# One instruction for the row statistics of two slabs, with their numbers taken in turn

## The chip, the cores and the metric

The kernel runs on one core of a Trainium2 chip. The metric is the device time of one execution in microseconds; the profile shows one execution, from the first instruction to the last, and the time of that execution is given beside it.

The engines are TensorE (PE, matrix products; PEld is its loading of weights), VectorE (DVE), ScalarE (ACT), GpSimd (POOL) and SyncE (SP, which issues most transfers). Each works through its own instructions in order; they meet through semaphores.

## The reference, cut to what matters

A graph has 100,000 nodes with 96 numbers each and 50,000 edges, sorted by target. Three layers follow each other, and a row norm (mean and variance over the 96 numbers of a row) stands in front of the first, behind each of the first two, and in front of the third.

```
h = relu(layernorm(x))
x = x + L0(h):                      # twice, with W0/b0/g0/be0 and W1/b1/g1/be1:
    h = h @ W;  h = segment_sum(h[src] * norm, dst) + b     # self loops included
    h = tanh(h)
    h = (h - mean(h)) * rsqrt(var(h) + 1e-5) * g + be
h = relu(layernorm(x))
x = x + relu(relu((h + segment_sum(relu(h[src] + edge_attr), dst)) @ W1 + b1) @ W2 + b2)
```

## The kernel before, in words

The nodes are cut into 98 blocks of 1,024 rows: 128 partitions, and on each partition 8 slabs of 96 numbers. A row is thus one slab on one partition, and the slabs of a tile lie 384 bytes apart (96 numbers of 4 bytes), or 392 where two more columns belong to a row.

After a preparation (degrees, tables of indices) the kernel has four stages.

- *Row norms.* For each block DVE takes the statistics; ACT and POOL scale the rows (ACT lines 1079 and 1082, POOL line 716), and SP stores them in a table in memory.
- *Layer 0 and layer 1.* POOL gathers rows of the table for the edges (line 702). ACT and DVE split them in two parts (lines 1137 and 912), DVE writes one-hot tiles (line 938), PE adds the edges to their targets with them (line 1263) and multiplies by the weights (line 1279), ACT takes the tanh (line 1104). DVE takes row statistics of the result (tile `y_f`), and ACT applies them. Layer 0 also shifts x on DVE (line 980). In layer 1 DVE multiplies by a gain (line 1002), POOL adds x (line 689), and DVE takes the statistics of that sum as well (tile `stat_b`, from `rows_f`).
- *Layer 2.* Messages and two products, without row statistics. DVE adds the edge attributes to the gathered rows at line 1022.

The statistics are taken in `moments`, line 873: one instruction for each slab, 8 for each block. Its six results are the count, the mean and the sum of squared differences of the numbers at even places, and the same for those at odd places. `inverse_root` puts the two halves together (lines 820 to 834) and takes the reciprocal root of the variance with three steps of Newton's method (lines 839 to 861). It works on a batch of four blocks, 32 columns at a time, so that its instructions are small.

These small instructions are not issued in one go. `small0`, `small1` and `small2` are generators that stop behind each instruction; they wait in the queue `waiting`, and `tick()` issues one instruction of the first of them. `moments` calls `tick()` between the slabs, `one_hots` behind each one-hot tile, and some others behind their work. So a small instruction stands between two long ones, and the one that depends on it comes later. `small0` ends in the scales and shifts that ACT and POOL wait for (lines 887 and 891), `small1` of layer 0 in lines 958 to 966, of layer 1 in line 955, `small2` in line 972. `rest()` issues all that is left.

The tiles `stat_a` and `stat_b` exist twice and are used by batches in turn. `small0` and `small1` wait with their first instruction until ACT has applied the scales of the batch before the last (line 885 and the like).

Of the kernel before, what the change touches and what calls it, by code (L numbers as in the profile page):

```python
# [163 lines left out]
def gnn_kernel(nc, x, src, dst, edge_attr, w0, b0, g0, be0, w1, b1, g1, be1, mw1, mb1, mw2, mb2, out):  # L164
# [3 lines left out]
    ALU = mybir.AluOpType  # L168
# [4 lines left out]
    N, D = x.shape  # L173
    E = src.shape[0]
    P, S = 128, 8
# [13 lines left out]
    EPS = 1e-5  # L189
# [5 lines left out]
    COLS4 = 4 * S  # L195
# [69 lines left out]
    with ctx:  # L265
# [29 lines left out]
        with fast:  # L295
# [9 lines left out]
            ds2 = sb("ds2", [P, COLS, 2])  # L305
            starts = sb("starts", [1, SUPERS], i32)
            x_f = sbs("x_f", X_RING, [P, S, D])
            stat_a, stat_b = sbs("stat_a", 2, [P, COLS4, 6]), sbs("stat_b", 2, [P, COLS4, 6])
            mean_a, scale_a, shift_a, var_a, rstd_a, mean_b, var_c = (
                sbs(n, 2, [P, COLS4]) for n in ("mean_a", "scale_a", "shift_a", "var_a", "rstd_a", "mean_b", "var_c"))  # L310
            diff_f, sum_f, diff2_f, neg_f, square_f, gap_f = (
                sb(n, [P, COLS4]) for n in ("diff_f", "sum_f", "diff2_f", "neg_f", "square_f", "gap_f"))
            guess_f, power_f = sb("guess_f", [P, COLS4], i32), sbs("power_f", 3, [P, COLS4], i32)
            hot = sbs("hot", HOTS, [P, S * P], f32r)
            got_f = sbs("got_f", QUADS, [P, 4 * (D + 3)])
# [488 lines left out]
        def fast_vector(dve, step):  # L804
# [9 lines left out]
                while waiting:  # L814
                    tick()

            def inverse_root(st, at, mean2_t, var_t, to, c):

                dve.wait_ge(v_step, at)
                dve.tensor_tensor(diff_f[:, 0:c], st[:, 0:c, 1], st[:, 0:c, 4], ALU.subtract).then_inc(v_step, 1)  # L820
                at = step.up()
                yield True
                dve.tensor_tensor(mean2_t[:, 0:c], st[:, 0:c, 1], st[:, 0:c, 4], ALU.add)
                yield True
                dve.scalar_tensor_tensor(out=sum_f[:, 0:c], in0=st[:, 0:c, 2], scalar=EPS * D, in1=st[:, 0:c, 5],
                                         op0=ALU.add, op1=ALU.add)
                yield True
                dve.wait_ge(v_step, at)
                dve.scalar_tensor_tensor(out=diff2_f[:, 0:c], in0=diff_f[:, 0:c], scalar=0.25, in1=diff_f[:, 0:c],
                                         op0=ALU.mult, op1=ALU.mult).then_inc(v_step, 1)  # L830
                at = step.up()
                yield True
                dve.wait_ge(v_step, at)
                dve.scalar_tensor_tensor(out=var_t[:, 0:c], in0=sum_f[:, 0:c], scalar=1.0 / D,
                                         in1=diff2_f[:, 0:c], op0=ALU.mult, op1=ALU.add).then_inc(v_step, 1)
                at = step.up()
                yield True
                dve.wait_ge(v_step, at)
                dve.tensor_scalar(guess_f[:, 0:c], var_t[:, 0:c].bitcast(i32), 1, None, ALU.logical_shift_right)
                yield True  # L840
                dve.tensor_scalar(neg_f[:, 0:c], var_t[:, 0:c], -0.5, None, ALU.mult).then_inc(v_step, 1)
                at = step.up()
                yield True
                dve.wait_ge(v_step, at)
                dve.tensor_scalar(power_f[0][:, 0:c], guess_f[:, 0:c], -1.0, float(ROOT_GUESS), ALU.mult, ALU.add
                                  ).then_inc(v_step, 1)
                at = step.up()
                for k in range(3):
                    y = power_f[k][:, 0:c].bitcast(fp32)
                    end = to if k == 2 else power_f[k + 1][:, 0:c].bitcast(fp32)  # L850
                    yield True
                    dve.wait_ge(v_step, at)
                    dve.tensor_tensor(square_f[:, 0:c], y, y, ALU.mult).then_inc(v_step, 1)
                    at = step.up()
                    yield True
                    dve.wait_ge(v_step, at)
                    dve.tensor_tensor(gap_f[:, 0:c], square_f[:, 0:c], neg_f[:, 0:c], ALU.mult).then_inc(v_step, 1)
                    at = step.up()
                    yield True
                    dve.wait_ge(v_step, at)  # L860
                    dve.scalar_tensor_tensor(out=end, in0=gap_f[:, 0:c], scalar=1.5, in1=y, op0=ALU.add, op1=ALU.mult
                                             ).then_inc(v_step, 1)
                    at = step.up()
                yield True
                dve.wait_ge(v_step, at)

            def batch_free(stage, n):
                if stored_before(stage, n):
                    dve.wait_ge(stored[n % 3], stored_before(stage, n))

            def moments(st, i, tile):
                for s in range(S):
                    last = dve.bn_stats(st[:, i % 4 * S + s, :], tile[:, s, :])  # L873
                    if s < S - 1:
                        tick()
                if ends_batch(i):
                    last.then_inc(v_step, 1)
                    return step.up()
                return None

            def small0(n, at):
                c, j = batch_cols(n), n % 2
                cols = slice(4 * n * S, 4 * n * S + c)
                if n >= 2:
                    dve.wait_ge(applied, 4 * n - 4)
                yield from inverse_root(stat_a[j], at, mean_a[j], var_a[j], rstd_a[j][:, 0:c], c)
                dve.tensor_tensor(scale_a[j][:, 0:c], rstd_a[j][:, 0:c], ds2[:, cols, 0], ALU.mult).then_inc(v_step, 1)
                at = step.up()
                yield True
                dve.wait_ge(v_step, at)  # L890
                dve.scalar_tensor_tensor(out=shift_a[j][:, 0:c], in0=mean_a[j][:, 0:c], scalar=-0.5,
                                         in1=scale_a[j][:, 0:c], op0=ALU.mult, op1=ALU.mult).then_inc(scales_done, 1)
                yield True
                batch_free(0, n)
                dve.tensor_copy(batch_rows(n, D + 1)[:, 0:c, D], ds2[:, cols, 1]).then_inc(cols_done, 1)

            for i in range(BLOCKS):
                k, n = i % len(x0_f), i // 4
                dve.wait_ge(x0_in[k], 16 * (i // len(x0_f) + 1))
                at = moments(stat_a[n % 2], i, x0_f[k])  # L900
                if at:
                    waiting.append(small0(n, at))
            rest()
# [38 lines left out]
            def small1(layer, n, at):  # L942

                c, j = batch_cols(n), n % 2
                cols = slice(4 * n * S, 4 * n * S + c)
                if n >= 2:
                    if layer == 0:
                        dve.wait_ge(applied, BLOCKS + 4 * n - 4)
                    else:
                        dve.wait_ge(normed_f, 4 * n - 4)  # L950
                else:
                    dve.wait_ge(applied, (layer + 1) * BLOCKS)
                yield from inverse_root(stat_a[j], at, mean_a[j], var_a[j], rstd_a[j][:, 0:c], c)
                if layer == 1:
                    dve.scalar_tensor_tensor(out=shift_a[j][:, 0:c], in0=mean_a[j][:, 0:c], scalar=-0.5,
                                             in1=rstd_a[j][:, 0:c], op0=ALU.mult, op1=ALU.mult).then_inc(scales_done, 1)
                    return
                dve.tensor_tensor(scale_a[j][:, 0:c], rstd_a[j][:, 0:c], ds2[:, cols, 0], ALU.mult  # L958
                                  ).then_inc(scales_done, 1)
                yield True  # L960
                batch_free(1, n)
                dve.wait_ge(scales_done, (layer + 1) * BATCHES + n + 1)
                dve.scalar_tensor_tensor(out=batch_rows(n, D + 3)[:, 0:c, D], in0=mean_a[j][:, 0:c], scalar=0.5,
                                         in1=scale_a[j][:, 0:c], op0=ALU.mult, op1=ALU.mult)
                yield True
                dve.tensor_copy(batch_rows(n, D + 3)[:, 0:c, D + 1:D + 3], ds2[:, cols, :]).then_inc(cols_done, 1)

            def small2(n, at):
                c, j = batch_cols(n), n % 2
                rows_n = batch_rows(n, D + 2)  # L970
                yield from inverse_root(stat_b[j], at, mean_b[j], var_c[j], rows_n[:, 0:c, D + 1], c)
                dve.scalar_tensor_tensor(out=rows_n[:, 0:c, D], in0=mean_b[j][:, 0:c], scalar=-0.5,
                                         in1=rows_n[:, 0:c, D + 1], op0=ALU.mult, op1=ALU.mult).then_inc(cols_done, 1)

            def shift_x(i):
                k = i % X_RING
# [1144 lines left out]
```

## Time and profile before

| | us |
|---|---|
| median of three runs | 2889.8 |
| lowest and highest of them | 2885.09, 2891.92 |
| the profiled execution | 2884.79 |
| span of the profile | 2883.0 |

Over the whole span PE is busy 73% of the time, DVE 81%, ACT 70% and POOL 62%. The mean granted clock of TensorE is 0.899 of its full speed. Busy time is the time in which an instruction of the engine is under way; one that waits for a shared way to memory counts as busy. Instructions of an engine overlap a little: the next starts before the last has written its results, so that the time from one start to the next is shorter than the duration.

### The profile page before, as it was taken

How to read it: one execution, taken by the hardware profiler on the slowest of the kernel's cores; microseconds unless marked ns; L12 is line 12 of the kernel's file. 1: busy time of each engine (PE TensorE's matmuls, PEld its weight loads, DVE VectorE, ACT ScalarE, POOL GpSimd, SP SyncE). 2: the span in 40 equal slices, each digit the busy share in tenths (PEclk: the TensorE clock that was granted, in tenths of full speed). 3: DMA queues.
4: the chain of work that ended last, by engine and by line, in shares of the span. 5: the costliest groups of instructions: out<-in, count | busy, mean ns of one | idle time of the engine just before them, and what ended most of it. 6: DMA issues, size and time to landing. Idle time of an engine off the chain costs nothing.

```text
span 2883.0 us, 53972 instructions
## 1 busy us (share of the span) xinstructions
PE 2100.9 (73%) x15433; PEld 1879.5 (65%) x15433; DVE 2332.1 (81%) x8137; ACT 2016.7 (70%) x5708; POOL 1785.3 (62%) x2717
## 2 busy tenths in 40 slices
PE   0200028999999886577777777788289999999988
PEld 0100028888889876467667676677168888887877
DVE  4999848888889784499999799899868787777665
ACT  0039966888888594476666566667488999988766
POOL 4025667777777726787676765664377776765540
PEclk9999999999999887778888788878589999999879
DMA  0059957888888665245544455444356665655443
GB/s 14 1 216 383 370 199 239 280 278 279 277 286 283 206 241 168 78 148 157 157 150 145 144 158 157 125 150 138 123 143 179 181 177 171 173 166 158 142 116 104
DMA packets 262164, 523.50 MB, mean 182 GB/s; under 512 B 101225, under 2 KB 102260, under 8 KB 261864
## 3 DMA queue, kind: packets, MB, share of 16 engines
q1 hardware_dynamic: 217325, 451.15, 45.9%
q0 software_dynamic: 43680, 68.58, 11.0%
q8 instruction: 132, 2.16, 0.3%
q14 instruction: 168, 1.38, 0.2%
q10 hardware_dynamic: 859, 0.23, 0.0%
HBM read 324.98 MB, written 194.81 MB: 180 GB/s over the span
## 4 chain that ended last, share of the span: by engine, by line
PE 37%; DVE 28%; POOL 13%; ACT 12%; issue 6%; DMA 3%; SPq 1%; POOLq 0%; ACTq 0%; DVEq 0%
PE ps L1263 17%; POOL got_f_ L702 12%; DVE hot_ L938 7%; ACT rows_f_ L1079 6%; PE ps L1298 6%; PE ps L1308 5%; PE ps L1248 4%; DVE stat_b_ L873 4%; PE ps L1279 3%; DVE stat_a_ L873 3%; DMA got_f_<-table,src_of 3%; DVE hot_p_ L767 2%; DVE y_f_ L1002 2%; DVE low_f_ L912 2%; ACT rows_f_ L1116 1%
## 5 line engine op out<-in xcount | busy, mean ns | idle before, releaser
L702 POOL DMA_INDIRECT got_f_<-table,src_of x1365 | 1448.7, 1061 | 703.7 <-issue 369.4
L1263 PE MATMUL ps<-hot_,high_f_ 128*96 128x304 f32 (+46 forms) x3750 | 1020.7, 309 | 303.5 <-DVE hot_ L938 300.7
L1263 PE MATMUL ps<-hot_,low_f_ 128*96 128x304 f32 (+46 forms) x3750 | 991.2, 303 | 0.0
L1263 PEld LDWEIGHTS ps<-hot_,high_f_ 128*96 128x96 f32 (+1 forms) x3750 | 684.0, 182 | 381.7 <-issue 215.7
L938 DVE TENSOR_SCALAR hot_<-node_at,dst_of 128x368 fp32r<-128x368 f32 (+33 forms) x1875 | 837.7, 486 | 37.8 <-PE ps L1263 36.1
L1263 PEld LDWEIGHTS ps<-hot_,low_f_ 128*96 128x96 f32 (+1 forms) x3750 | 687.1, 183 | 32.4 <-issue 0.2
L1104 ACT ACTIVATE y_f_<-ps,ds 128x96 f32<-128x96 f32 x1568 | 386.5, 372 | 247.8 <-POOL rows_f_ L689 174.0
L1092 ACT COPY z_f_<-ps 97x1024 f32<-97x1024 f32 (+2 forms) x294 | 300.5, 1022 | 193.7 <-PE ps L1263 192.9
L1248 PE MATMUL ps<-ident_f,in_f_ 128*97 128x128 f32 (+1 forms) x1568 | 223.3, 290 | 265.5 <-DMA in_f_<-table 265.5
L873 DVE BATCH_NORM_STATS2 stat_a_<-y_f_ 128x6 f32<-128x96 f32 x1952 | 383.9, 242 | 2.9 <-ACT y_f_ L1104 2.9
L1248 PEld LDWEIGHTS ps<-ident_f,in_f_ 128*97 128x97 f32 (+1 forms) x1568 | 195.8, 179 | 265.8 <-DMA in_f_<-table 265.8
L1125 ACT ACTIVATE y_f_<-y_f_,shift_a_,rstd_a_ 128x96 f32<-128x96 f32 x784 | 293.0, 505 | 0.0
L1170 ACT ACTIVATE x_f_<-in_f_ 128x96 f32<-128x96 f32 x784 | 290.8, 459 | 0.0
L912 DVE TENSOR_TENSOR low_f_<-got_f_,high_f_ 128x388 fp32r<-128x388 f32 (+7 forms) x252 | 133.0, 528 | 160.7 <-ACT high_f_ L1137 160.3
L1137 ACT CAST high_f_<-got_f_ 128x388 fp32r<-128x388 f32 (+7 forms) x252 | 123.2, 511 | 174.4 <-DMA got_f_<-table,src_of 159.7
L1308 PEld LDWEIGHTS ps<-mw2a_f,rows_f_ 97*128 97x128 f32 x1568 | 192.8, 194 | 51.5 <-issue 51.5
L1116 ACT ACTIVATE rows_f_<-y_f_,scale_a_ 128x96 f32<-128x96 f32 x784 | 223.1, 435 | 0.2 <-DVE scale_a_ L958 0.2
L689 POOL TENSOR_TENSOR rows_f_<-y_f_,x_f_ 128x768 f32<-128x768 f32 x98 | 177.1, 1823 | 73.5 <-DVE y_f_ L1002 72.6
L1279 PE MATMUL ps<-w1a_f,z_f_ 99*128 99x96 f32 x1568 | 218.4, 298 | 0.0
L873 DVE BATCH_NORM_STATS2 stat_b_<-rows_f_ 128x6 f32<-128x96 f32 x784 | 152.9, 242 | 78.9 <-POOL rows_f_ L689 78.9
L1279 PEld LDWEIGHTS ps<-w1a_f,z_f_ 99*128 99x128 f32 x1568 | 206.4, 212 | 0.0
L1279 PE MATMUL ps<-w0a_f,z_f_ 97*128 97x96 f32 x1568 | 202.7, 285 | 0.0
(117 smaller groups left out, 2816.3 us busy)
## 6 DMA issues: line engine op xcount, KB each, us to landing
x_f_<-in_x SPq DMA_DIRECT2D x146, 384.0 KB, 5.4
table<-rows_f_ SPq DMA_DIRECT2D x98, 396.0 KB
in_f_<-table SPq DMA_DIRECT2D x98, 396.0 KB
table<-rows_f_ SPq DMA_DIRECT2D x98, 392.0 KB
in_f_<-table SPq DMA_DIRECT2D x98, 392.0 KB
table<-rows_f_ SPq DMA_DIRECT2D x98, 388.0 KB
in_f_<-table SPq DMA_DIRECT2D x98, 388.0 KB
skip<-x_f_ SPq DMA_DIRECT2D x97, 384.0 KB, 3.5
```

Source lines behind the costliest of these rows:

```text
L702: pool.indirect_dma_start(out=got_f[g][:, u * w:(u + 1) * w], out_offset=None, in_=table[:, :], in_offset=bass.IndirectOffsetOnAxis(ap=src ...
L873: last = dve.bn_stats(st[:, i % 4 * S + s, :], tile[:, s, :])
L938: dve.tensor_scalar(hot_view(slot, pw), node_at[:, :, 0:pw], float(b * BLOCK + p0 * S), dst_of[:, c:c + 1], ALU.add, ALU.is_equal).then_in ...
L1092: act.copy(z_f[i % 2][0:w, :].rearrange("p (h c) -> p h c", h=2), ps[done % 2][0:w, :, :]).then_inc(evicted, 1)
L1104: last = act.activation(y_f[i % Y_RING][:, s, :], ps[2 + i % 2][:, s // 4, k:k + D], ACT.Tanh, scale=ds2[:, i * S + s, 0:1])
L1116: last = act.activation(to[:, s, 0:D], y[:, s, :], ACT.Copy, scale=scale_a[n % 2][:, c:c + 1])
L1125: last = act.activation(y[:, s, :], y[:, s, :], ACT.Identity, bias=shift_a[n % 2][:, c:c + 1], scale=rstd_a[n % 2][:, c:c + 1])
L1170: last = act.activation(x_f[i % X_RING][:, s, :], own[:, s, 0:D], ACT.Relu, bias=own[:, s, D:D + 1], scale=own[:, s, D + 1:D + 2])
L1248: last = pe.matmul(acc[0:w, s // 4, k:k + P], own[:, s, 0:w], ident_f[:, :], start=s % 4 == 0, stop=False, is_transpose=True, skip_group_c ...
L1263: last = pe.matmul(acc[0:w, h, :].rearrange("m (s p) -> m s p", p=P)[:, :, p0:p0 + pw], part[:, u * wide_w:u * wide_w + w], hot_view(slot, ...
L1279: last = pe.matmul(to[:, s // 4, s % 4 * D:(s % 4 + 1) * D], z_f[i % 2][0:w, s * P:(s + 1) * P], (w0a_f, w1a_f)[layer][:, :], start=True, ...
L1308: last = pe.matmul(ps[3][:, s // 4, s % 4 * D:(s % 4 + 1) * D], hid_f[i % 2][:, s * P:(s + 1) * P], mw2a_f[:, :], start=True, stop=True)
```

## The change

One statistics instruction takes two slabs. Its input is a view of two neighbouring slabs in which the slab is the innermost dimension: number 0 of the first slab, number 0 of the second, number 1 of the first, and so on. The numbers at even places are then one row and those at odd places the next, and the six results are two complete sets of three. The statistics tiles hold three numbers for each row.

With that the halves need no joining. Lines 820, 823, 825 and 829 go, and line 834 becomes a `tensor_scalar` on the sum of squared differences. The readers of the mean take it from the statistics tile with a factor of -1 or 1 in place of -0.5 or 0.5. As the mean is now read late from a tile that is used again, `moments` waits in front of a new batch for the last reader of that tile (`mean_read`). In the row norms two calls of `tick()` are added behind each block's statistics.

```diff
-            stat_a, stat_b = sbs("stat_a", 2, [P, COLS4, 6]), sbs("stat_b", 2, [P, COLS4, 6])
+            stat_a, stat_b = sbs("stat_a", 2, [P, COLS4, 3]), sbs("stat_b", 2, [P, COLS4, 3])
...
-            def inverse_root(st, at, mean2_t, var_t, to, c):
+            def inverse_root(st, at, var_t, to, c):
 
                 dve.wait_ge(v_step, at)
-                dve.tensor_tensor(diff_f[:, 0:c], st[:, 0:c, 1], st[:, 0:c, 4], ALU.subtract).then_inc(v_step, 1)
-                at = step.up()
-                yield True
-                dve.tensor_tensor(mean2_t[:, 0:c], st[:, 0:c, 1], st[:, 0:c, 4], ALU.add)
-                yield True
-                dve.scalar_tensor_tensor(out=sum_f[:, 0:c], in0=st[:, 0:c, 2], scalar=EPS * D, in1=st[:, 0:c, 5],
-                                         op0=ALU.add, op1=ALU.add)
-                yield True
-                dve.wait_ge(v_step, at)
-                dve.scalar_tensor_tensor(out=diff2_f[:, 0:c], in0=diff_f[:, 0:c], scalar=0.25, in1=diff_f[:, 0:c],
-                                         op0=ALU.mult, op1=ALU.mult).then_inc(v_step, 1)
-                at = step.up()
-                yield True
-                dve.wait_ge(v_step, at)
-                dve.scalar_tensor_tensor(out=var_t[:, 0:c], in0=sum_f[:, 0:c], scalar=1.0 / D,
-                                         in1=diff2_f[:, 0:c], op0=ALU.mult, op1=ALU.add).then_inc(v_step, 1)
+                dve.tensor_scalar(var_t[:, 0:c], st[:, 0:c, 2], 1.0 / D, EPS, ALU.mult, ALU.add).then_inc(v_step, 1)
                 at = step.up()
...
             def moments(st, i, tile):
-                for s in range(S):
-                    last = dve.bn_stats(st[:, i % 4 * S + s, :], tile[:, s, :])
-                    if s < S - 1:
+                if i % 4 == 0 and id(st) in mean_read:
+                    dve.wait_ge(*mean_read[id(st)])
+                for s in range(0, S, 2):
+                    c = i % 4 * S + s
+                    last = dve.bn_stats(st[:, c:c + 2, :].rearrange("p c k -> p (c k)"),
+                                        tile[:, s:s + 2, :].rearrange("p c d -> p d c"))
+                    if s < S - 2:
                         tick()
...
-                dve.scalar_tensor_tensor(out=shift_a[j][:, 0:c], in0=mean_a[j][:, 0:c], scalar=-0.5,
+                dve.scalar_tensor_tensor(out=shift_a[j][:, 0:c], in0=stat_a[j][:, 0:c, 1], scalar=-1.0,
                                          in1=scale_a[j][:, 0:c], op0=ALU.mult, op1=ALU.mult).then_inc(scales_done, 1)
+                mean_read[id(stat_a[j])] = scales_done, n + 1
...
                 at = moments(stat_a[n % 2], i, x0_f[k])
+                tick()
+                tick()
                 if at:
                     waiting.append(small0(n, at))
```

The other readers of the mean (lines 955, 963 and 972) change in the same way.

## Rows read from the trace of the kernel before

**Rows 1.** Busy time by stage (stretch: length, engines with instructions, PEclk, DMA, GB/s).

```profile
core 0: us, PE busy (x) PEld busy (x) DVE busy (x) ACT busy (x) POOL busy (x), PEclk, DMA share, GB/s
176.00:398.00 222.00, 0.00 (x0) 0.00 (x0) 189.50 (x1284) 208.04 (x588) 123.80 (x294) 1.00 0.92 347
398.00:1088.00 690.00, 607.84 (x4852) 573.53 (x4852) 563.32 (x2133) 535.75 (x1793) 495.99 (x455) 0.93 0.79 260
1222.00:2072.00 850.00, 625.34 (x4181) 573.46 (x4179) 793.76 (x3011) 554.96 (x1631) 549.64 (x453) 0.80 0.47 145
2072.00:2883.00 811.00, 756.22 (x5244) 630.01 (x5244) 591.88 (x1263) 660.32 (x1533) 478.42 (x456) 0.94 0.54 156
```

**Rows 2.** Waits of DVE, 176 to 398 us (us in total, times, longest).

```profile
DVE diff_f L820 <- ACT rows_f_ L1082: 19.8, 19, 3.2
```

**Rows 3.** Groups of POOL, 430 to 1030 us (busy, mean ns, idle before and releasers).

```profile
L702 POOL DMA_INDIRECT got_f_<-table,src_of x430 | 470.1, 1093 | 131.1 <-issue 118.6 <-PE ps L1263 12.5
```

**Rows 4.** Waits of DVE, 430 to 1030 us.

```profile
DVE low_f_ L912 <- ACT high_f_ L1137: 89.0, 52, 4.0
```

**Rows 5.** Waits of DVE, 1222 to 2072 us.

```profile
DVE stat_b_ L873 <- POOL rows_f_ L689: 48.6, 8, 9.2
```

**Rows 6.** Timeline of DVE in layer 1, 1531 to 1541 us (start, duration).

```profile
1531.76 0.20 DVE L823 TENSOR_TENSOR mean_a_<-stat_a_ 128x32 f32<-128x32 f32 x1
1531.87 0.25 DVE L873 BATCH_NORM_STATS2 stat_b_<-rows_f_ 128x6 f32<-128x96 f32 x1
...
1532.33 0.17 DVE L829 SCALAR_TENSOR_TENSOR diff_f<-diff_f 128x32 f32<-128x32 f32 x1
1532.42 0.25 DVE L873 BATCH_NORM_STATS2 stat_b_<-rows_f_ 128x6 f32<-128x96 f32 x1
...
1533.34 2.27 DVE L845 TENSOR_SCALAR power_f_<-guess_f 128x32 int32<-128x32 int32 x1
...
1539.61 0.56 DVE L873 BATCH_NORM_STATS2 stat_a_<-y_f_ 128x6 f32<-128x96 f32 x3
```

**Rows 7.** Groups of DVE by shape, whole span: message addition over 96 and 192 numbers.

```profile
L1022 DVE TENSOR_TENSOR got_f_<-got_f_,attr_f_ 128x96 f32<-128x96 f32 x10 | 2.6, 258 | 2.5 <-ACT got_f_ L1158 2.5
...
L1022 DVE TENSOR_TENSOR got_f_<-got_f_,attr_f_ 128x192 f32<-128x192 f32 x5 | 1.8, 359 | 2.5 <-ACT got_f_ L1158 2.5
```

**Rows 8.** Single lines of DVE, layer 0 and layer 1 (shortest/median/longest, ns).

```profile
L825 DVE SCALAR_TENSOR_TENSOR sum_f<-stat_a_ x25: 179/205/211, 458.2 to 1075.9; 128x32 f32<-128x32 f32 x24, 128x16 f32<-128x16 f32 x1
...
L829 DVE SCALAR_TENSOR_TENSOR diff_f<-diff_f x25: 169/180/230, 458.7 to 1076.0; 128x32 f32<-128x32 f32 x24, 128x16 f32<-128x16 f32 x1
...
L972 DVE SCALAR_TENSOR_TENSOR rows_f_<-mean_b_,rows_f_ x25: 190/197/1654, 1258.6 to 2082.9; 128x32 f32<-128x32 f32 x24, 128x16 f32<-128x16 f32 x1
...
L955 DVE SCALAR_TENSOR_TENSOR shift_a_<-mean_a_,rstd_a_ x25: 164/172/229, 1151.3 to 2049.8; 128x32 f32<-128x32 f32 x24, 128x16 f32<-128x16 f32 x1
```

**Rows 9.** Timeline of DVE in layer 0 around line 963.

```profile
885.22 0.21 DVE L963 SCALAR_TENSOR_TENSOR rows_f_<-mean_a_,scale_a_ 128x32 f32<-128x32 f32 x1
885.32 0.25 DVE L873 BATCH_NORM_STATS2 stat_a_<-y_f_ 128x6 f32<-128x96 f32 x1
```

**Rows 10.** Busy time of lines 820, 823, 825, 829 (in this order), 1222 to 2072.

```profile
1222.00:2072.00 850.00, 14.03 (x46) 0.80 0.47 145
...
1222.00:2072.00 850.00, 19.34 (x46) 0.80 0.47 145
...
1222.00:2072.00 850.00, 19.57 (x46) 0.80 0.47 145
...
1222.00:2072.00 850.00, 11.81 (x46) 0.80 0.47 145
```

**Rows 11.** Timeline of DVE at the end of layer 0, where nothing stands between.

```profile
1076.94 0.17 DVE L853 TENSOR_TENSOR square_f<-power_f_ 128x16 f32<-128x16 f32 x1
1077.15 0.17 DVE L857 TENSOR_TENSOR gap_f<-square_f,neg_f 128x16 f32<-128x16 f32 x1
```

**Rows 12.** Busy time of line 873, 1222 to 2072 us.

```profile
1222.00:2072.00 850.00, 285.47 (x1447) 0.80 0.47 145
```

More of the change, by code:

```diff
@@ L307, in gnn_kernel @@
             x_f = sbs("x_f", X_RING, [P, S, D])
-            stat_a, stat_b = sbs("stat_a", 2, [P, COLS4, 6]), sbs("stat_b", 2, [P, COLS4, 6])
[L309 to L312, printed above, removed]
+            stat_a, stat_b = sbs("stat_a", 2, [P, COLS4, 3]), sbs("stat_b", 2, [P, COLS4, 3])
+            scale_a, shift_a, var_a, rstd_a, var_c = (
+                sbs(n, 2, [P, COLS4]) for n in ("scale_a", "shift_a", "var_a", "rstd_a", "var_c"))
+            neg_f, square_f, gap_f = (sb(n, [P, COLS4]) for n in ("neg_f", "square_f", "gap_f"))
             guess_f, power_f = sb("guess_f", [P, COLS4], i32), sbs("power_f", 3, [P, COLS4], i32)
@@ L869, in batch_free @@
                     dve.wait_ge(stored[n % 3], stored_before(stage, n))
+            mean_read = {}
             def moments(st, i, tile):
-                for s in range(S):
-                    last = dve.bn_stats(st[:, i % 4 * S + s, :], tile[:, s, :])
-                    if s < S - 1:
+                if i % 4 == 0 and id(st) in mean_read:
[5 more added lines that the diff above has]
+                    if s < S - 2:
                         tick()
@@ L885, in small0 @@
                     dve.wait_ge(applied, 4 * n - 4)
-                yield from inverse_root(stat_a[j], at, mean_a[j], var_a[j], rstd_a[j][:, 0:c], c)
+                yield from inverse_root(stat_a[j], at, var_a[j], rstd_a[j][:, 0:c], c)
                 dve.tensor_tensor(scale_a[j][:, 0:c], rstd_a[j][:, 0:c], ds2[:, cols, 0], ALU.mult).then_inc(v_step, 1)
@@ L952, in small1 @@
                     dve.wait_ge(applied, (layer + 1) * BLOCKS)
-                yield from inverse_root(stat_a[j], at, mean_a[j], var_a[j], rstd_a[j][:, 0:c], c)
+                yield from inverse_root(stat_a[j], at, var_a[j], rstd_a[j][:, 0:c], c)
                 if layer == 1:
-                    dve.scalar_tensor_tensor(out=shift_a[j][:, 0:c], in0=mean_a[j][:, 0:c], scalar=-0.5,
+                    dve.scalar_tensor_tensor(out=shift_a[j][:, 0:c], in0=stat_a[j][:, 0:c, 1], scalar=-1.0,
                                              in1=rstd_a[j][:, 0:c], op0=ALU.mult, op1=ALU.mult).then_inc(scales_done, 1)
+                    mean_read[id(stat_a[j])] = scales_done, 2 * BATCHES + n + 1
                     return
@@ L962, in small1 @@
                 dve.wait_ge(scales_done, (layer + 1) * BATCHES + n + 1)
-                dve.scalar_tensor_tensor(out=batch_rows(n, D + 3)[:, 0:c, D], in0=mean_a[j][:, 0:c], scalar=0.5,
-                                         in1=scale_a[j][:, 0:c], op0=ALU.mult, op1=ALU.mult)
+                dve.scalar_tensor_tensor(out=batch_rows(n, D + 3)[:, 0:c, D], in0=stat_a[j][:, 0:c, 1], scalar=1.0,
+                                         in1=scale_a[j][:, 0:c], op0=ALU.mult, op1=ALU.mult).then_inc(v_step, 1)
+                mean_read[id(stat_a[j])] = v_step, step.up()
                 yield True
@@ L970, in small2 @@
                 rows_n = batch_rows(n, D + 2)
-                yield from inverse_root(stat_b[j], at, mean_b[j], var_c[j], rows_n[:, 0:c, D + 1], c)
-                dve.scalar_tensor_tensor(out=rows_n[:, 0:c, D], in0=mean_b[j][:, 0:c], scalar=-0.5,
+                yield from inverse_root(stat_b[j], at, var_c[j], rows_n[:, 0:c, D + 1], c)
+                dve.scalar_tensor_tensor(out=rows_n[:, 0:c, D], in0=stat_b[j][:, 0:c, 1], scalar=-1.0,
                                          in1=rows_n[:, 0:c, D + 1], op0=ALU.mult, op1=ALU.mult).then_inc(cols_done, 1)
+                mean_read[id(stat_b[j])] = cols_done, 2 * BATCHES + n + 1
             def shift_x(i):
```

## The prediction

> **What bounds the kernel now.** I read the page first: VectorE (DVE) is the busiest engine, but only on average, so the next view is the busy time of each stage [rows 1]. The kernel has four stages behind its preparation, and DVE's part differs in each. The stage of row norms runs from 176 to 398 us, layer 0 to 1088, layer 1 to 2072 (its first 134 us are a start with idle engines and are not in the rows), layer 2 to the end.
>
> In the row norms ScalarE (ACT) is busy 208 of 222 us. Its own rhythm is 208.04 / 98 = 2.12 us a block. DVE is busy 189.5 us and waits 19.8 us for ACT [rows 2]. So ACT sets the pace, and DVE has some 20 us to give.
>
> In layer 0 the queue of gathers on GpSimd (POOL) sets the pace. 430 gathers are busy 470 us, and 131 us pass between them, mostly plain issue: 601 us for a window of 600 [rows 3]. DVE waits 89 us there for rows that POOL has not yet brought [rows 4].
>
> In layer 1 DVE is the bound: 793.8 of 850 us busy [rows 1], 48.6 of the rest a wait for POOL's addition [rows 5]. Layer 2 has no row statistics. So the change is worth what it does to DVE in layer 1, and in the row norms only once DVE passes ACT.
>
> **The change, part by part.** *The statistics.* 3,136 instructions over 96 numbers become 1,568 over 192. Three statistics in a row take 0.56 us with 0.24 for the last, so they start (0.56 - 0.24) / 2 = 0.16 us apart [rows 6]; a pair costs 0.32 us now. What twice the length costs when the numbers lie side by side is shown by the message addition: 359 ns for 192 against 258 ns for 96, so 0.10 us more [rows 7], 1.05 ns a number. If order were free, the new instruction would cost 0.16 + 0.10 = 0.26 us, and a pair would gain 0.06.
>
> But its numbers don't lie side by side. Each read is 384 bytes away from the one before it, there and back. No such statistic is in the trace, so I bound it by the small instructions that read with a stride. Lines 823 and 825 read numbers that lie 24 bytes apart in the statistics tiles; line 829 reads packed ones, 32 numbers each time. In the timeline, line 823 holds the engine 0.11 us until the next start, line 829 holds it 0.09 [rows 6]. That is 0.02 us for 32 numbers, so at least 0.12 us for 192. By duration, line 825 has a median of 205 ns and line 829 of 180; line 972, which reads 392 bytes apart, has 197 against 172 for line 955, which doesn't [rows 8]. That is 25 ns for 32, or 0.15 us for 192. Lines 972 and 955 differ in their writes too. A write with such a stride alone keeps the next start at 0.10 us (line 963 [rows 9]), no later than a packed one's 0.09 by more than a step of the view, so the cost is the reads'. The upper end is that every number costs a second turn of 1.05 ns, 0.20 us. The first few reads of an instruction may hide in its fixed part, which would make 32 numbers look cheaper for each number than 192. So I take 0.18 us, between the strided row's 0.15 and the full second turn. The new instruction then costs 0.26 + 0.18 = 0.44 us, and a pair loses 0.12. Ends: it loses 0.06 (with 0.12) to 0.14 (with 0.20).
>
> The Trainium skill speaks against the change here too: Advanced Engine Details and Errata, Memory Cachelines, says that SBUF is read in lines of 16 bytes, that at least two hits on a line are needed to hide its latency, and that a new line for each access costs extra. The strided rows agree with it [rows 6, 8]; it gives no price. By it, reads that alternate between two lines pay each time, as in the sum below; were reads priced by their number alone, the time would be the first rival's.
>
> *The small instructions.* Each batch of four blocks loses lines 820, 823, 825 and 829 from its chain; line 834 becomes one of another form. Undisturbed they hold DVE about 0.12 + 0.12 + 0.12 + 0.09 = 0.45 us [rows 6]. In layer 1 they are busy 14.0 + 19.3 + 19.6 + 11.8 = 64.8 us for 46 batches [rows 10], because POOL's addition holds them up now and then (such a stall is line 845 with 2.27 us [rows 6]). Of the 184 durations some 0.08 us each lies under the next instruction: 50 us of engine time at most, 46 x 0.45 = 21 at least. I take 30: POOL's additions stay, and what stalls now at line 823 will stall at the next instruction of that kind; only what the longer statistics cover goes.
>
> *Steps of the chain.* The statistics of a block now give three turns to the waiting small work in place of seven. In the row norms two turns are added behind them: 5 a block, for 16 steps, so 3.2 blocks where 20 steps took 2.9 of 7 each. ACT waits for the scales at line 891, but has the batch before to work on for 4 x 2.12 = 8.5 us, which covers this. The two turns that follow each other are dependent: alone, line 853 to line 857 is 0.21 us [rows 11] where it is 0.09 between other work, so about three times 0.12 us a batch is new. In layers 0 and 1 the one-hot tiles give turns as well, so nothing starves.
>
> *The new waits.* Before a statistics tile is overwritten, DVE waits for its own last reader of two batches ago. Behind it stand the next statistics, and behind them everything on DVE; but that reader was issued on the same engine about 0.8 of a block earlier, so I price it at nothing. No transfer is added, and no queue is passed.
>
> **The sum.** *Layer 1:* the window has 1,447 statistics [rows 12], 723 pairs: 723 x 0.12 = 87 us more, 30 less for small work, and 10 of the 56 us in which DVE idles now are taken up: +47. Ends: 43 - 50 = -7, and 101 - 21 = +80. *Row norms:* 392 pairs add 47, the small work gives back 24.5 x 0.45 = 11, the dependent turns cost 24.5 x 0.36 = 9: 45, of which 20 fill DVE's wait for ACT. DVE passes ACT: +25, ends +2 and +33. *Layer 0:* 47 - 11 = 36 us of work stand against 89 us of waiting for gathers. Only the end of the layer, behind the last gather, can show it: +5, ends 0 and +20. Together +77 (-5 to +133). The profiled execution took 2884.8 us, so 2962; it lies 5 us below the median of the runs shown (2889.8). I give 2960.
>
> **Rivals.** *The order is free (faster, 0.20).* If both lines that the reads alternate between stay at hand, a pair gains 0.06. What decides it is one number: an instruction under 0.32 us. For it: each line is read four times in a row of turns, which no row above does. Against it: every strided read in the rows pays. Layer 1 then loses 43 + 30 = 73 us of DVE work, of which some 13 come back, since POOL's gathers and additions are the next in line with 550 busy us; the row norms stay with ACT and layer 0 with the gathers. That gives 2885 - 60 = 2825. The Trainium skill (VectorE: DVE Perf Modes, Rules for kernel authors) advises fewer instructions, and by that rule alone it would go this way; the fixed part that it saves is there in the trace [rows 6, 7].
>
> *The price is small (within 0.2%, 0.07).* At 0.12 us for the stride, layer 1 is about even if the stalls vanish too, and the row norms gain only 2: 2880 to 2895.
>
> *The turns starve ACT (slower still, part of the slower case).* If the scales came over 8.5 us behind their statistics, ACT would stand in every batch; one more block of lag, 2.5 us for 24 batches, would be +60 in the row norms alone, 3020. The covered margin speaks against it.
>
> **How the numbers follow.** A measurement of this kernel tells about 0.2% (6 us) from no change. Slower: 0.73, from the strided rows; same 0.07; faster 0.20. The slower case's own range is 2905 to 3015. To hold eight in ten, the range reaches down over part of the free-order case: 2840 to 3010.
>
> **What would show it.** In the changed profile: the mean of the statistics and the start-to-start time of several in a row (0.44 us by me, 0.26 by the first rival); DVE no longer waiting for ACT in the row norms, and ACT waiting for line 891's successor; layer 0 as long as before; layer 1 longer by about 50 us with DVE as full as now. I am wrong if the new statistics start less than 0.32 us apart, if the stalls by POOL shrink by more than 50 us, or if layer 0 grows by more than its margin allows.

## The result, and the profile after

The changed kernel takes 2837.9 us (median of four runs, 2833.7 to 2842.3) against 2887.5 us of the kernel before on the same chip: a ratio of 0.983, with an interval from 0.981 to 0.985. I had forecast 2960 us, 73 us slower; it is 50 us faster. It is the rival in which the order of the reads is free.

The profiled execution after took 2833.7 us with a span of 2831.7. The first view is the busy time by stage, the answer to [rows 1]:

```profile
core 0: us, PE busy (x) PEld busy (x) DVE busy (x) ACT busy (x) POOL busy (x), PEclk, DMA share, GB/s
176.00:397.00 221.00, 0.00 (x0) 0.00 (x0) 157.79 (x792) 208.06 (x588) 121.21 (x294) 1.00 0.92 349
397.00:1075.00 678.00, 605.88 (x4852) 576.53 (x4852) 531.04 (x1641) 535.42 (x1793) 486.86 (x455) 0.94 0.80 264
1209.00:2027.00 818.00, 616.54 (x4180) 572.28 (x4178) 728.78 (x2109) 553.21 (x1631) 561.76 (x453) 0.80 0.49 151
2027.00:2832.00 805.00, 753.41 (x5244) 627.48 (x5244) 588.17 (x1237) 660.09 (x1533) 477.33 (x455) 0.94 0.55 157
```

DVE lost work in every stage that has statistics. The row norms stay as long as they were (221 us, 222 before), because ScalarE sets their pace. Layer 0 is 12 us shorter, the part of layer 1 in the window 32, and its start as long as before (134 us). Layer 2, which the change doesn't touch, is 6 us shorter in this pair of profiles.

Next, the price of the instruction. These are a stretch of DVE's timeline in layer 1 (start, duration) and its groups by shape over the whole span:

```profile
1504.91 1.15 DVE L862 BATCH_NORM_STATS2 stat_a_<-y_f_ 128x6 f32<-128x192 f32 x4
1505.97 0.94 DVE L998 TENSOR_TENSOR y_f_<-y_f_,gain_f 128x768 f32<-128x768 f32 x1
1506.83 0.17 DVE L819 TENSOR_SCALAR var_a_<-stat_a_ 128x32 f32<-128x32 f32 x1
...
1510.02 2.31 DVE L845 SCALAR_TENSOR_TENSOR power_f_<-gap_f,power_f_ 128x32 f32<-128x32 f32 x1
```

```profile
L862 DVE BATCH_NORM_STATS2 stat_a_<-y_f_ 128x6 f32<-128x192 f32 x976 | 307.5, 351 | 4.0 <-ACT y_f_ L1100 4.0
L862 DVE BATCH_NORM_STATS2 stat_b_<-rows_f_ 128x6 f32<-128x192 f32 x392 | 121.7, 346 | 96.5 <-POOL rows_f_ L688 96.5
```

Four statistics hold the engine from 1504.91 to 1505.97, 0.265 us each. That is the 0.26 that I had worked out for reads that lie side by side [rows 7], and not the 0.44 that I took. The stall at 1510.02 is of the kind that [rows 6] show; it is still there. It ends with an addition of GpSimd, the first line below. Where several additions follow each other a stall is longer: the other two lines give the shortest, median and longest time of one small instruction of layer 1, in the kernel before (three additions in a row) and in the changed one (two).

```profile
1510.45 1.82 POOL L688 TENSOR_TENSOR rows_f_<-y_f_,x_f_ 128x768 f32<-128x768 f32 x1
...
L861 DVE SCALAR_TENSOR_TENSOR rstd_a_<-gap_f,power_f_ x23: 164/171/5969, 1244.8 to 2049.6; 128x32 f32<-128x32 f32 x22, 128x16 f32<-128x16 f32 x1
...
L845 DVE SCALAR_TENSOR_TENSOR rows_f_<-gap_f,power_f_ x23: 189/204/4230, 1244.9 to 2017.9; 128x32 f32<-128x32 f32 x23
```

Last, the waits: of DVE in the row norms, of DVE in layer 1, and the gathers of layer 0 from 430 to 1020 us, the answers to [rows 2], [rows 5] and [rows 3].

```profile
DVE var_a_ L819 <- ACT rows_f_ L1078: 47.3, 23, 3.8
```

```profile
DVE stat_b_ L862 <- POOL rows_f_ L688: 67.2, 11, 10.1
DVE low_f_ L905 <- ACT high_f_ L1133: 13.1, 12, 2.3
DVE hot_ L931 <- PE ps L1259: 8.3, 23, 0.9
```

```profile
L701 POOL DMA_INDIRECT got_f_<-table,src_of x429 | 459.8, 1072 | 130.7 <-issue 120.7 <-PE ps L1259 10.1
```

In the row norms DVE waits 47 us for ScalarE where it waited 20: all that it saves is waited away. In the window of layer 1 it is busy 794 - 729 = 65 us less and waits 89 us where it idled 56: about half of the saving arrives. In layer 0 the gathers still follow each other with little but issue between them (121 of 131 us), but one takes 1,072 ns on average instead of 1,093.

### The profile page after: what moved, and what is told of

Its sections match the earlier page's. It is cut to its first block, busy times and chain, and to the rows that moved or that the text cites. A ratio compares the mean times of both kernels' runs of the same rounds, so it can differ in the third digit from the quotient of the medians.

```text
span 2831.7 us, 52100 instructions
## 1 busy us (share of the span) xinstructions
PE 2087.9 (74%) x15433; PEld 1879.5 (66%) x15433; DVE 2197.3 (78%) x6169; ACT 2014.4 (71%) x5708; POOL 1784.3 (63%) x2717
## 4 chain that ended last, share of the span: by engine, by line
PE 42%; DVE 21%; ACT 14%; POOL 13%; issue 6%; DMA 3%; SPq 1%; POOLq 0%; ACTq 0%; DVEq 0%
PE ps L1259 20%; POOL got_f_ L701 12%; ACT rows_f_ L1075 6%; PE ps L1294 6%; PE ps L1304 6%; DVE hot_ L931 6%; PE ps L1244 5%; PE ps L1275 5%; DVE stat_b_ L862 2%; DMA got_f_<-table,src_of 2%; DVE hot_p_ L766 2%; DVE stat_a_ L862 2%; DVE y_f_ L998 2%; ACT y_f_ L1100 1%; DVE low_f_ L905 1%
## 5 line engine op out<-in xcount | busy, mean ns | idle before, releaser
L862 DVE BATCH_NORM_STATS2 stat_a_<-y_f_ 128x6 f32<-128x192 f32 x976 | 307.5, 351 | 4.0 <-ACT y_f_ L1100 4.0
L862 DVE BATCH_NORM_STATS2 stat_b_<-rows_f_ 128x6 f32<-128x192 f32 x392 | 121.7, 346 | 96.5 <-POOL rows_f_ L688 96.5
```

The source lines that it names most:

```text
L862: last = dve.bn_stats(st[:, c:c + 2, :].rearrange("p c k -> p (c k)"), tile[:, s:s + 2, :].rearrange("p c d -> p d c"))
```

## The experiments

My theory behind the result: two rows in turn are read at full speed. It left open why the strided small instructions of [rows 6] and [rows 8] do pay. The rivals were a surcharge that is fixed for each instruction, and one that only two strided inputs cause.

### Packed order

```diff
-                                        tile[:, s:s + 2, :].rearrange("p c d -> p d c"))
+                                        tile[:, s:s + 2, :])
```

> The changed kernel, but each statistics instruction reads its two slabs one behind the other, packed, in place of in turn (its results then mix the two rows; the count of instructions and numbers is the same). If the order of the reads is free for this instruction, it takes the time of the changed kernel, 2838 us within 6, and 0.26 us from start to start. If the order still costs something that the mean hides, as my prediction had it, it is faster: for each 0.01 us of price some 7 us in layer 1, so below 2830.

Measured: 2840.5 us (ratio 0.985, 0.983 to 0.987). The order of the two rows costs nothing that the kernel's time can show. By the mean duration it costs 5 ns at most: the statistics of `y_f` take 346 ns here where the changed kernel's take 351, those of `rows_f` 345 where they take 346.

```profile
L862 DVE BATCH_NORM_STATS2 stat_a_<-y_f_ 128x6 f32<-128x192 f32 x976 | 302.1, 346 | 4.1 <-ACT y_f_ L1100 4.1
```

### Test instructions with strides

Behind DVE's last work stand rows of four equal instructions, which read `rows_f` and write to `got_f`; nothing uses the results. The loops `for t in ...` that make four of each are left out here and in the next section.

```diff
+            by6 = far[:, 0:1152].rearrange("p (n k) -> p n k", k=6)
+            by16 = far[:, 0:3072].rearrange("p (n k) -> p n k", k=16)
...
+                dve.bn_stats(t[:, 0:6], far[:, 0:192])
+                dve.bn_stats(t[:, 6:12], far[:, 0:192].rearrange("p (c d) -> p d c", c=2))
+                dve.bn_stats(t[:, 12:18], by6[:, :, 0])
+                dve.bn_stats(t[:, 18:24], by16[:, :, 0])
+                dve.bn_stats(t[:, 24:30], far[:, 0:32])
+                dve.bn_stats(t[:, 30:36], by6[:, 0:32, 0])
+                dve.tensor_tensor(t[:, 36:228], far[:, 0:192], far[:, 192:384], ALU.add)
+                dve.tensor_tensor(t[:, 0:192], by6[:, :, 0], far[:, 192:384], ALU.add)
+                dve.tensor_tensor(t[:, 0:192], by6[:, :, 0], by6[:, :, 3], ALU.add)
...
```

> The changed kernel with a row of test instructions on DVE behind its last work, four of each kind: statistics over 192 and 32 numbers that are packed, in turn from two rows, 24 bytes apart and 64 bytes apart, and additions over 192, 96 and 32 numbers with no, one or two inputs 24 bytes apart. Theory 1, the surcharge of strided small instructions is fixed for each instruction: about 0.02 us for 32, 96 and 192 numbers alike, and statistics start 0.26 us apart in every order. Theory 2, each read of a line that is not at hand costs, and two lines in turn stay at hand: in turn 0.26 us, but 24 and 64 bytes apart 0.38 to 0.46 us for 192, and the additions lose 0.12 to 0.20 us. Theory 3, the surcharge comes from two inputs that are both strided: one strided input is free, two cost in proportion to the count.

The timeline of DVE. Lines 1056 to 1066 are the first to the sixth instruction of the diff, lines 1068 to 1072 the three additions; line 1074 adds with both inputs 64 bytes apart. The time from one row's start to the next is four instructions.

```profile
2833.86 1.14 DVE L1056 BATCH_NORM_STATS2 got_f_<-rows_f_ 128x6 f32<-128x192 f32 x4
2834.91 1.13 DVE L1058 BATCH_NORM_STATS2 got_f_<-rows_f_ 128x6 f32<-128x192 f32 x4
2835.96 1.65 DVE L1060 BATCH_NORM_STATS2 got_f_<-rows_f_ 128x6 f32<-128x192 f32 x4
2837.53 1.60 DVE L1062 BATCH_NORM_STATS2 got_f_<-rows_f_ 128x6 f32<-128x192 f32 x4
2839.05 0.45 DVE L1064 BATCH_NORM_STATS2 got_f_<-rows_f_ 128x6 f32<-128x32 f32 x4
2839.43 0.54 DVE L1066 BATCH_NORM_STATS2 got_f_<-rows_f_ 128x6 f32<-128x32 f32 x4
2839.89 1.14 DVE L1068 TENSOR_TENSOR got_f_<-rows_f_ 128x192 f32<-128x192 f32 x4
2840.95 1.67 DVE L1070 TENSOR_TENSOR got_f_<-rows_f_ 128x192 f32<-128x192 f32 x4
2842.55 1.69 DVE L1072 TENSOR_TENSOR got_f_<-rows_f_ 128x192 f32<-128x192 f32 x4
2844.16 1.63 DVE L1074 TENSOR_TENSOR got_f_<-rows_f_ 128x192 f32<-128x192 f32 x4
```

Packed and in turn from two rows alike: 1.05 / 4 = 0.26 us. From one row with steps of 24 bytes 1.57 / 4 = 0.39, of 64 bytes 1.52 / 4 = 0.38. So 192 strided numbers cost 0.13 us more, 0.7 ns for each. With 32 numbers it is 0.46 / 4 against 0.38 / 4, 0.02 us: in proportion, not fixed. Additions go from 0.265 to 0.40 us with one strided input and no further with two. Theory 2 holds, the two others fall.

### More rows in turn

```diff
+                dve.bn_stats(t[:, 0:6], far[:, 0:192].rearrange("p (c k) -> p k c", k=96)[:, 0:96, :])
+                dve.bn_stats(t[:, 6:12], far[:, 0:288].rearrange("p (c k) -> p k c", k=96)[:, 0:64, :])
+                dve.bn_stats(t[:, 12:18], far[:, 0:384].rearrange("p (c k) -> p k c", k=96)[:, 0:48, :])
...
+                dve.bn_stats(t[:, 42:48], far[:, 0:192].rearrange("p (c q r) -> p r q c", c=2, r=4))
+                dve.bn_stats(t[:, 48:54], far[:, 0:192].rearrange("p (q r) -> p r q", r=4))
+                dve.bn_stats(t[:, 54:60], far[:, 0:192].rearrange("p (q r) -> p r q", r=2))
+                dve.bn_stats(t[:, 60:66], far[:, 0:576].rearrange("p (n k) -> p n k", k=3)[:, :, 0])
...
```

> The changed kernel with more test instructions on DVE behind its last work: statistics over 192 numbers taken in turn from 2, 3, 4, 6 and 8 rows, from two rows that lie 1 and 4 KB apart, from two rows and from one with steps of four numbers (so that a line is never met twice in a row of reads), with steps of two and of three numbers; and additions that take 2 and 8 rows in turn. If a few lines stay at hand, 0.26 us holds up to some number of rows and then goes to 0.39 us. If only two streams stay at hand, three rows already cost 0.39. If what counts is how often a line is met within a few reads, steps of two and three numbers are free and of four cost 0.38.

The timeline again, four of a kind in each row: 2, 3, 4, 6 and 8 rows (lines 1054 to 1062), two rows 4 and 1 KB apart (1064, 1066), two rows in steps of four numbers (1068), one row in steps of four, two and three (1070 to 1074); lines 1076 and 1078 are the additions with 2 and 8 rows in turn.

```profile
2832.70 1.15 DVE L1054 BATCH_NORM_STATS2 got_f_<-rows_f_ 128x6 f32<-128x192 f32 x4
2833.77 1.20 DVE L1056 BATCH_NORM_STATS2 got_f_<-rows_f_ 128x6 f32<-128x192 f32 x4
2834.88 1.61 DVE L1058 BATCH_NORM_STATS2 got_f_<-rows_f_ 128x6 f32<-128x192 f32 x4
2836.42 1.61 DVE L1060 BATCH_NORM_STATS2 got_f_<-rows_f_ 128x6 f32<-128x192 f32 x4
2837.94 1.61 DVE L1062 BATCH_NORM_STATS2 got_f_<-rows_f_ 128x6 f32<-128x192 f32 x4
2839.47 1.13 DVE L1064 BATCH_NORM_STATS2 got_f_<-rows_f_ 128x6 f32<-128x192 f32 x4
2840.52 1.13 DVE L1066 BATCH_NORM_STATS2 got_f_<-rows_f_ 128x6 f32<-128x192 f32 x4
2841.57 1.75 DVE L1068 BATCH_NORM_STATS2 got_f_<-rows_f_ 128x6 f32<-128x192 f32 x4
2843.24 1.67 DVE L1070 BATCH_NORM_STATS2 got_f_<-rows_f_ 128x6 f32<-128x192 f32 x4
2844.82 1.12 DVE L1072 BATCH_NORM_STATS2 got_f_<-rows_f_ 128x6 f32<-128x192 f32 x4
2845.86 1.33 DVE L1074 BATCH_NORM_STATS2 got_f_<-rows_f_ 128x6 f32<-128x192 f32 x4
2847.10 1.14 DVE L1076 TENSOR_TENSOR got_f_<-rows_f_ 128x192 f32<-128x192 f32 x4
2848.17 2.19 DVE L1078 TENSOR_TENSOR got_f_<-rows_f_ 128x192 f32<-128x192 f32 x4
```

From start to start and divided by four: 0.27, 0.28 and 0.385 us for 2, 3 and 4 rows; 0.42 and 0.395 in steps of four; 0.26 in steps of two; 0.31 in steps of three. Two rows are free, three nearly, four cost the full surcharge, and six and eight no more (0.38). Steps of two numbers are free, and of four they pay. Two rows 1 or 4 KB apart were free as well (0.26). So it is not that only two streams stay at hand. A few lines that stay at hand fit the counts of rows; how often a line is met fits the steps but for those of three, which were to be free. What the engine keeps at hand is not shown. One row fits neither: the addition that takes one input from 8 rows, 96 bytes apart, needs 2.19 us for four, about 0.53 each, twice the surcharge of a strided input.

### Two rows in turn, each line once

The change itself, with the price that I had expected of it put in. The four passes over a row change only the order of the sums.

```diff
-                                        tile[:, s:s + 2, :].rearrange("p c d -> p d c"))
+                                        tile[:, s:s + 2, :].rearrange("p c (q r) -> p r q c", r=4))
```

> The changed kernel with the same two rows in turn, but each row read in steps of four numbers, four passes over it: the sums are the same, and each read is of another line than the reads just before it, which is what I had expected of the change itself. With the price of 0.13 us that the test instructions show, a pair costs 0.39 us where it was 0.32 before. My sum with that number in place of 0.44 gives 51 - 30 - 10 = 11 in layer 1, 5 in the row norms and 3 in layer 0: 2904. If layer 1 passes every addition of work on, it is the changed kernel and 728 x 0.13 = 95 us in layer 1 and some 10 each in the other two: 2940. If DVE has so much room that the price is hidden, 2840.

Measured: 2930.2 us, a ratio of 1.015 (1.011 to 1.019), 45 us slower than the kernel before. The ends of the stages show in the last start of ScalarE's line 1078 (row norms) and 1112 (layer 0) and of GpSimd's line 688 (layer 1), here in this kernel:

```profile
L1078 ACT ACTIVATE rows_f_<-y_f_ x48: 426/427/435, 217.2 to 409.2; 128x288 f32<-128x288 f32 x48
...
L1112 ACT ACTIVATE rows_f_<-y_f_,scale_a_ x784: 358/418/578, 479.2 to 1098.5; 128x96 f32<-128x96 f32 x196
...
L688 POOL TENSOR_TENSOR rows_f_<-y_f_,x_f_ x98: 1801/1816/1848, 1221.7 to 2115.1; 128x768 f32<-128x768 f32 x98
```

In the kernel before the three are at 397.3, 1087.2 and 2071.2. So the row norms grew by 12 us, layer 0 by nothing (689.3 - 689.9) and layer 1 by 33 (1016.6 - 984.0). The time lies between the 2904 and the 2940 of the expectation. As this instruction holds the engine 0.42 us (line 1068 of the test instructions) and not 0.39, a pair loses 0.10, and my sum gives: layer 1 723 x 0.10 - 30 - 10 = 32, row norms 39 - 11 + 9 - 20 = 17, layer 0 5, together 54.

Against the changed kernel, from which it differs in the order of the reads alone, layer 0 is 11 us longer (689.3 - 678.3; there the three starts are 396.2, 1074.5 and 2025.0), and the gathers of 430 to 1030 us are as long as in the kernel before:

```profile
L701 POOL DMA_INDIRECT got_f_<-table,src_of x430 | 470.3, 1094 | 131.1 <-issue 119.5 <-PE ps L1259 11.6
```

### The two parts apart

Four small instructions put back into the changed kernel (left out here: their waits and turns, and two more turns in the row norms, to issue them):

```diff
+                dve.tensor_tensor(diff_f[:, 0:c], st[:, 0:c, 1], st[:, 0:c, 2], ALU.subtract).then_inc(v_step, 1)
...
+                dve.tensor_tensor(mean_d[:, 0:c], st[:, 0:c, 1], st[:, 0:c, 2], ALU.add)
...
+                dve.scalar_tensor_tensor(out=sum_f[:, 0:c], in0=st[:, 0:c, 1], scalar=EPS * D, in1=st[:, 0:c, 2],
+                                         op0=ALU.add, op1=ALU.add)
...
+                dve.scalar_tensor_tensor(out=diff2_f[:, 0:c], in0=diff_f[:, 0:c], scalar=0.25, in1=diff_f[:, 0:c],
+                                         op0=ALU.mult, op1=ALU.mult).then_inc(v_step, 1)
```

> The changed kernel with four small instructions of the old kind put back into the chain of each batch (same forms, over the statistics tile; their results are not used), and four turns behind each block's statistics in the row norms. What it loses is the worth of the four alone. If what counts is engine time with the stalls by GpSimd in it (50 us in layer 1), it is at 2865 us or above. If the stalls only move on to the next instruction and the undisturbed 21 us count, it is at 2850. If the instruction count of the statistics gave everything, it stays at 2838.

Measured: 2859.6 us, ratio 0.993 (0.990 to 0.995), between the 2850 and the 2865 of the expectation.

The other half, eight single statistics with the short chain:

```diff
-                for s in range(0, S, 2):
...
+                for s in range(S):
+                    last = dve.bn_stats(st[:, i % 4 * S + s, :], tile[:, s, :])
...
-                dve.tensor_scalar(var_t[:, 0:c], st[:, 0:c, 2], 1.0 / D, EPS, ALU.mult, ALU.add).then_inc(v_step, 1)
+                dve.tensor_scalar(var_t[:, 0:c], st[:, 0:c, 2], 2.0 / D, EPS, ALU.mult, ALU.add).then_inc(v_step, 1)
```

> The other half alone: eight statistics of one slab for each block as in the kernel before, but with the short chain (mean and variance are taken from the even places alone, so the numbers are those of half a row) and without the two added turns. If the two parts add up, its gain and the loss of the run with four small instructions are together the whole gain of 50 us: 2872 us if the small instructions are worth 15, 2858 if they are worth 30. If the statistics alone gave everything, 2887.

Measured: 2866.4 us, ratio 0.994 (0.992 to 0.996). So the statistics alone are worth 0.7% and the small instructions alone 0.6%; the whole is 1.7%. The sum is a little short of it, but the intervals, about 0.2% to each side, leave little of that certain.

### Away from GpSimd

Two versions follow from the waits. DVE now waits for ScalarE in the row norms, and in layer 1 for GpSimd's sums, while GpSimd's additions hold single instructions for 2 us and more. The first gives GpSimd one more slab to scale in the row norms, the second lets DVE add x in layer 1, with the same waits (`add_x` moves from POOL to DVE, one block behind the gain).

```diff
-    X_RING, Y_RING, HOTS, QUADS, ATTRS, ROWS_P = 10, 10, 6, 12, 5, 3
+    X_RING, Y_RING, HOTS, QUADS, ATTRS, ROWS_P = 10, 10, 6, 12, 5, 4
```

> The changed kernel with four slabs of a block in place of three scaled by GpSimd in the row norms, so ScalarE scales four in place of five. ScalarE sets the pace there with 2.12 us a block, and DVE has room since the change. If ScalarE is the only bound, a block loses about 0.35 us and the stage 98 x 0.35 = 34 us; the transfers, busy 0.92 of the stage, leave at most 8% of 221 us, 18 us, and I expect 10 to 18 us: 2820 to 2828. If GpSimd with 4 x 0.43 us a block or the transfers bind at once, no change: 2838.

```diff
+            def add_x(i):
...
+                dve.tensor_tensor(row_slabs(i, D + 2)[:, :, 0:D], y_f[i % Y_RING][:, :, :], x_f[k][:, :, :], ALU.add
+                                  ).then_inc(summed_f, 1)
+                tick()
...
+                    k = i - 9
+                    if layer == 1 and 0 <= k < BLOCKS:
+                        add_x(k)
```

> The changed kernel with the addition of x in layer 1 done by DVE in place of GpSimd. In layer 1 DVE instructions are held up while GpSimd adds (single ones take 2.3 us), and DVE waits 67 us for its sums. If these stalls, some 100 us, and the wait are worth more than 98 x 0.86 = 84 us of additions on DVE, layer 1 gets shorter by up to 80 us: 2760 to 2820. If the stalls come from GpSimd's gathers as well and stay, DVE gets only more work: 2870 or above.

Measured: 2814.8 us (ratio 0.975, 0.972 to 0.977) and 2682.5 us (0.928, 0.926 to 0.931). Both gain more than was expected. The first comes out 5 us under the range: its row norms take 199 us where they took 221, with the transfers busy 0.99 of the stage:

```profile
176.00:375.00 199.00, 0.00 (x0) 0.00 (x0) 170.49 (x792) 181.44 (x490) 159.53 (x392) 1.00 0.99 387
```

The second gains 155 us where 18 to 78 were expected. In it, DVE has no wait for GpSimd left in layer 1, and the small instructions run at their undisturbed length, 179 ns, although DVE does 90 additions more in this window (1209 to 1880 us; waits, then groups by shape):

```profile
DVE hot_ L915 <- PE ps L1256: 8.1, 26, 0.4
DVE rows_f_ L1035 <- DMA table<-rows_f_: 3.6, 1, 3.6
DVE low_f_ L889 <- ACT high_f_ L1130: 1.5, 1, 1.5
```

```profile
L970 DVE TENSOR_TENSOR rows_f_<-y_f_,x_f_ 128x768 f32<-128x768 f32 x90 | 85.4, 949 | 0.0
L992 DVE TENSOR_TENSOR y_f_<-y_f_,gain_f 128x768 f32<-128x768 f32 x89 | 83.5, 938 | 0.0
...
L821 DVE TENSOR_TENSOR square_f<-power_f_ 128x32 f32<-128x32 f32 x132 | 23.6, 179 | 0.3
L825 DVE TENSOR_TENSOR gap_f<-square_f,neg_f 128x32 f32<-128x32 f32 x132 | 23.6, 179 | 0.3
```

The stalls (some 140 us in the changed kernel, see below) and the wait for the sums (67) are gone, and 98 x 0.95 = 93 us of additions have come: 114 us. Where the other 41 come from is not shown; the edit also takes the additions out of GpSimd's queue, so that its gathers no longer stand behind them.

Both together, and the same edit on the kernel without the change:

> The changed kernel with both edits that helped by themselves: the addition of layer 1 on DVE and four slabs on GpSimd in the row norms. The two stages follow each other, so if the edits add up it takes 2682 - 23 = 2659 us; if the row norms only bring the wait for their transfers forward, 2682.

> The kernel before with the addition of layer 1 on DVE, without the change: what the change is worth where GpSimd no longer holds DVE up and no longer gives it its sums. Then nothing but DVE's own work sets layer 1. If the change takes 43 + 21 = 64 us of DVE work out of layer 1 and half of it was lost to the wait for GpSimd, this kernel is slower than the changed one with the same edit (2682) by 64 in layer 1 and 12 in layer 0: 2755 to 2760. If the change is worth the same 50 us everywhere, 2730.

Measured: 2652.6 us with both (ratio 0.919, 0.916 to 0.922), the fastest version here; and 2754.2 us for the kernel before with the addition on DVE (0.955, 0.952 to 0.957). So with the addition on DVE the change is worth 2754 - 2683 = 72 us, not 50 (76 by the two ratios). By the ends of the stages in the two profiles 63 of it are in layer 1 (851.3 - 788.7) and 6 in layer 0 (681.3 - 675.0).

## Why the prediction was wrong

**The step that failed** is the price of the reads, "I take 0.18 us, between the strided row's 0.15 and the full second turn". The runs showed next to nothing in its place: 0.26 us in all for two rows in turn, as for packed ones, 5 ns more at most in the kernel. So the change gained where I had it lose, and 2837.9 us lies just below the range that I gave. The rows that I took it from are right. A stride of 24 bytes costs 0.7 ns a number, in statistics as in additions, and in proportion to the count. What I carried over wrongly is that reads which alternate between two places are strided reads. In the strided rows every read meets a line for the first time; here each line is met in four turns, and one read of another line between two of them doesn't matter.

The Trainium skill's rule (Advanced Engine Details and Errata, Memory Cachelines), as I applied it, does not hold here for consecutive reads: two rows in turn change the line with every read and pay nothing. Where a line is not met again in the same pass, or is met twice in a row, the runs agree with it: steps of 16 bytes cost 0.395 us for 192 numbers, steps of 8 bytes, two hits a line, 0.26. I had named the difference under the free order ("each line is read four times in a row of turns") and given it 0.20, on no row against it but the strided ones.

**The rest of the sum** came near. With a price that is really paid (0.10 a pair, each line once), it gives 54 us, and 45 were measured: 33 in layer 1 where it says 32, 12 in the row norms where it says 17, none in layer 0 where it says 5. That the 30 and the 10 in layer 1 hold one by one is not shown.

**The free-order rival** was given as 2825, and 2838 came. That it came so near is in part luck: it gave all of its 60 us to layer 1, where 32 came, and 18 came in layers 0 and 2, where it had nothing. Of DVE's work in the window of layer 1, 65 us went, where 723 x 0.06 + 21 = 64 are the pairs and the undisturbed small instructions. That leaves 22 us for the small work, where I had 30: GpSimd's holds mostly move on; over the DVE instructions that overlap an addition of GpSimd in this window, the time above the shortest tenth of the same form sums to about 140 us before and after. Of the 65 us, 33 came back as waits, where I had 13: 19 for GpSimd's sums, 10 for ScalarE's part of the gathered rows, 4 for PE. With the addition on DVE there is no such wait, and layer 1 gives 63 us, where 64 were expected.

**Layer 0** was to give nothing in that case and gave 12 us. The gathers became shorter, 1,093 to 1,072 ns; for 430 that is 9 us. I had taken DVE's work there as hidden behind them, but their length moves with it: with the same instructions and only the reads slower (each line once) they take 1,094 ns again, and layer 0 is as long as before. How much it gives is less sure: 6 us in the pair with the addition on DVE (gathers of 1,077 and 1,062 ns), and the kernel before and that pair's slower one, alike in layer 0, differ there by 9 us. The Trainium skill (SBUF — State Buffer, section on the two separate sides) says that DVE and GpSimd share a pair of ports that one of them holds for a whole instruction, DVE only with instructions of certain kinds. The holds of DVE that end with GpSimd's additions agree with it. Whether these ports also make the gathers longer was not tried, so this part stays open.

**The row norms** went as said for the free order: ScalarE sets the pace, the two added turns and the new waits cost nothing that shows. ScalarE was not starved: it waits for DVE's scales once, 23.2 us at the start of the stage, where it waited 24.3. (My price for that rival, 3020, lay above the 3015 that I gave the slower case.)

## What to carry to other kernels

A view that takes two rows of four-byte numbers in turn was as fast on DVE here as a packed one, so statistics of two rows fit in one instruction, and the joining of halves goes. A price read from a strided row holds only for the same pattern of lines: a few test instructions behind the last work of a kernel settle it in one run. Before counting a saving on a full engine, look at what it waits for next: here half of it in layer 1 came back as waits, most of them for GpSimd's sums, and one moved addition was worth three times the change.

## What the runs showed of the hardware

For 192 numbers of four bytes on DVE: 0.26 us packed, in steps of 8 bytes, or from two rows in turn (384 bytes to 4 KB apart); 0.28 from three rows; 0.31 in steps of 12 bytes; 0.38 to 0.42 from four or more rows, or with each line met once in a pass. An addition takes 0.27 us packed or with one input from two rows in turn, 0.40 with a stride of 24 bytes, about 0.53 with one input from eight rows in turn. A small DVE instruction that meets an addition of GpSimd (1.8 us) took 2.3 us, one that met two or three in a row 4.2 and 6.0; without these additions the most frequent ones take 179 ns on average.
